# 16-head attentions: the copy of the values' sums out of PSUM on ScalarE instead of VectorE

### Which function is being tuned?

```python
q, k, v = split(norm(x) @ w_qkv)          # 16 heads of 8
q, k = rotary(q), rotary(k)
scores = q @ k.T / sqrt(8)                # 1024 x 1024 a head; causal in the third layer
x = x + (softmax(scores) @ v) @ w_out
```

### What was edited?

The step "finish" moves from VectorE's list to ScalarE's, with the same waits, at the same place of the shared order.

```diff
--- before.py
+++ after.py
@@ -536,6 +536,13 @@
                         q.wait_ge(sem["valued"], number["values", *seconds[j - PROBS][1:4]])
                     e.activation(prob[j % PROBS][:, lo:BANK], banks[n][:, lo:BANK], ACT.Exp,
                                  scale=scale).then_inc(emptied[n], 1)
+                if kind == "finish":
+                    c = step[2]
+                    q.wait_ge(sem["valued"], number[end_of_values[i, c]])
+                    if i:
+                        at, turned = slot["turn_back", i - 1, c]
+                        q.wait_ge(filled[at], turned)
+                    e.copy(ot[:, BANK * c:BANK * (c + 1)], banks[7]).then_inc(sem["finished"], 1)
                 if kind == "turn_o":
                     c = step[2]
                     q.wait_ge(filled[n], use)
@@ -601,13 +608,6 @@
                     e.tensor_copy(high, top[:, :, :]).then_inc(*chain.step())
                     q.wait_ge(*chain.now())
                     e.tensor_tensor(low, top[:, :, :], high.bitcast(F32), ALU.subtract).then_inc(sem["shifted"], 1)
-                if kind == "finish":
-                    c = step[2]
-                    q.wait_ge(sem["valued"], number[end_of_values[i, c]])
-                    if i:
-                        at, turned = slot["turn_back", i - 1, c]
-                        q.wait_ge(filled[at], turned)
-                    e.tensor_copy(ot[:, BANK * c:BANK * (c + 1)], banks[7]).then_inc(sem["finished"], 1)
                 if kind == "turn_back":
                     c = step[2]
                     of_heads = banks[n].rearrange("p (t g w) -> p t g w", t=TPB, g=HEADS_PER_UNIT)
```

### Where does the old version spend its time?

The page is one execution under the profiler, slowest core; times in us unless marked ns, Lnnn a source line. Parts: engine busy times, 40 slices in busy tenths (PEclk is TensorE's granted clock), DMA queues, the critical chain, the costliest instruction groups (busy, mean ns, idle before and its releaser), DMA issues. The chain is left out here.

```text
span 5427.0 us, 142807 instructions
## 1 busy us (share of the span) xinstructions
PE 4945.6 (91%) x59480; PEld 2993.1 (55%) x59480; DVE 4415.0 (81%) x9246; ACT 3591.0 (66%) x6391; POOL 2895.9 (53%) x3375
## 2 busy tenths in 40 slices
PE   5999996999999999999999999999986999978978
PEld 2333333666666666666666666666643555544445
DVE  5899995988888888988888889889944777767655
ACT  1777885777777777777777777777741667645522
POOL 1221002878877877787778777877731111024634
PEclk6999998999999999999999999999985999988989
DMA  0000002000000000000000000000000000000000
GB/s 22 1 1 1 1 1 70 14 8 12 25 14 10 10 25 14 10 10 25 13 10 10 25 14 15 10 10 14 4 3 24 2 2 2 2 15 1 1 1 16
DMA packets 46743, 63.26 MB, mean 12 GB/s; under 512 B 11260, under 2 KB 33602, under 8 KB 45202
## 3 DMA queue, kind: packets, MB, share of 16 engines
q1 hardware_dynamic: 46098, 54.14, 3.3%
HBM read 25.17 MB, written 4.19 MB: 5 GB/s over the span
## 5 line engine op out<-in xcount | busy, mean ns | idle before, releaser
L939 PE MATMUL psum<-b_w_qk,b_xst 128*128 128x512 f32 x1536 | 808.8, 609 | 11.1 <-DVE b_cross L1220 9.8
L1369 POOL TENSOR_TENSOR x<-x,b_norm 128x512 f32<-128x512 f32 x576 | 593.2, 1044 | 407.8 <-DVE b_norm L1236 407.8
L1015 PE MATMUL psum<-b_w_vo,b_mixed 128*128 128x128 f32 x6144 | 797.2, 278 | 3.5 <-ACT b_mixed L1116 3.3
L1015 PEld LDWEIGHTS psum<-b_w_vo,b_mixed 128*128 128x128 f32 x6144 | 736.9, 192 | 67.3 <-issue 50.2
L587 DVE TENSOR_REDUCE a_top<-psum 128x1 f32<-128x512 f32 x1024 | 637.6, 683 | 89.4 <-PE psum L434 87.5
L537 ACT ACTIVATE a_prob<-psum 128x512 f32<-128x512 f32 x1024 | 556.4, 601 | 136.0 <-PE psum L450 127.9
L1086 ACT ACTIVATE x<-psum 128x512 f32<-128x512 f32 x768 | 465.4, 606 | 156.4 <-DVE b_norm L1228 144.7
L1228 DVE TENSOR_REDUCE b_norm<-x 128x8 f32<-128x512 f32 x768 | 514.0, 672 | 67.2 <-ACT x L1086 63.7
L1116 ACT COPY b_mixed<-psum 128x512 f32<-128x512 f32 x768 | 411.0, 587 | 238.0 <-PE psum L1000 238.0
L1220 DVE TENSOR_TENSOR b_cross<-psum,b_table 128x512 f32<-128x512 f32 x768 | 522.5, 680 | 0.0
L587 DVE TENSOR_REDUCE c_top<-psum 128x1 f32<-128x512 f32 (+3 forms) x768 | 384.2, 552 | 156.2 <-PE psum L434 153.8
(11 more groups left out here) (314 smaller groups left out, 11135.0 us busy)
## 6 DMA issues: line engine op xcount, KB each, us to landing
b_prev<-b_xs_x SPq DMA_DIRECT2D x24, 384.0 KB
b_w_qk<-in_L_ffn_Wqkv SPq DMA_DIRECT2D x6, 1024.0 KB, 7.2
b_shifted_x<-y SPq DMA_DIRECT2D x24, 224.0 KB, 2.5
b_shifted_f<-y SPq DMA_DIRECT2D x24, 224.0 KB, 2.5
b_w_v<-in_L_ffn_Wqkv SPq DMA_DIRECT2D x6, 512.0 KB, 7.4
b_w_o<-in_L_ffn_Wo SPq DMA_DIRECT2D x6, 512.0 KB, 9.2
b_prev<-b_xs_x SPq DMA_DIRECT2D x24, 112.0 KB
x<-in_L_attn_x SPq DMA_DIRECT2D x4, 512.0 KB, 5.9
```

What stands on the lines that cost most here:

```text
L939: e.matmul(banks[n], xst_of(l, b)[:, P * t:P * (t + 1)], w_qk[l % 2][:, BANK * c:BANK * (c + 1)], start=True, stop=True).then_inc(filled[n ...
L1015: made = e.matmul(banks[n][:, 0:D], mixed[:, h, :], w_vo[l % 2][:, h, :], start=h == 0, stop=h == 2 * PAIRS - 1)
L1369: e.tensor_tensor(rh, rh, bcast(norm[i % 2][:, 1, HPC * c:HPC * (c + 1)], 2, LDIM), ALU.mult).then_inc(sem["scaled"], 1)
```

### What were the times without the change?

| | |
|---|---|
| time, median of 3 (lowest to highest) | 5441.41 us (5434.16 to 5448.59) |
| the profiled execution's own time | 5428.46 us |
| its span in the profile | 5427.0 us |
| granted TensorE clock, mean | 0.948 |
| 250 to 450 us (first attention): TensorE, VectorE, ScalarE, GpSimd busy | 184.64, 184.10, 160.19, 32.58 us of 200 |
| 4450 to 4640 us (second attention): the same | 181.60, 144.89, 130.27, 23.48 us of 190 |
| the copy out of bank 7 (L610) | 32 times in each attention, 681 ns median; first attention 164.5 to 870.5 us, second 4214.9 to 4766.3 us |

### What was predicted before the run?

In the first attention VectorE was taken as near its limit, with TensorE's scores waiting for its row maxima. Gains of 13 us (first attention) and 8 us (second), minus 5 us on ScalarE, gave 16 us less: 5425 us, range 5406 to 5443.

### Did it help?

About level: a run takes 0.44% less time than it did.

With both attentions' copies on ScalarE the kernel took 5412.49 us (median of 6, 5406.53 to 5417.47), the kernel before 5435.89 us (5420.1 to 5448.59) beside it: ratio 0.9956, 95% interval 0.9941 to 0.9971, so 23.4 us less. The profiled execution took 5416.59 us, its span was 5415.2 us (5427.0 before), the mean granted clock 0.946 (0.948 before).

What follows compares the result with a forecast made beforehand.

Steps and rivals of the forecast that it cites:

- TensorE's scores wait for the maxima: First attention: VectorE near its limit, maxima 468.1 of 550 us; TensorE's scores wait 40.5 us in all for them.
- The most that could come off: Both attentions: 64 VectorE copies following one another at about 0.60 us, at most 38 us, not all on the path.
- For the first attention: 32 copies leaving VectorE's order of maxima there: 0.4 us each taken, 13 us less.
- For the causal attention: Second attention, TensorE waits less for maxima (10.3 and 5.4 us): 0.25 us for each of 32 copies, 8 us less.
- ScalarE was to give back 5 us: Both attentions: ScalarE's copies stand ahead of exponentials the values' matmuls need soon, giving back perhaps 5 us.
- The strongest way to the other side: ScalarE waits at the copy, holding TensorE up 0.3 us more each: 19 us, 5460 us; slower by over 0.3%: 0.09.
- The sum, 16 us less: Whole kernel: 13 + 8 - 5 = 16 us less, 5425 us.
- the first term: First attention's gain: 0.4 us for each of 32 copies, 13 us less.
- the third: ScalarE's copies in both attentions give back perhaps 5 us, subtracted from the gain.

### Why was the prediction right, and where its sizes were off?

The main cause: a copy of 0.68 us left VectorE's strict order of row maxima, for which TensorE was waiting. Kernel after: 5412.49 us against 5435.89 us, ratio 0.9956 (0.9941 to 0.9971). When one unrelated VectorE instruction of 0.68 us was put at each of the 64 old places, with ScalarE still copying, the whole gain was gone: ratio to the kernel before 1.0001 (0.9991 to 1.0011). By an estimate from the executions' clocks about 16 us of the 23.4 us came off the units themselves, and the rest goes with a higher clock.

Predicted were 5425 us, between 5406 and 5443 us; measured 5412.49 us. Point by point.

- TensorE's scores wait for the maxima, and the copy lies in front of them: right. In the first attention TensorE's stop behind a copy was 0.70 us and became 0.42 us; in the causal attention it was 0.71 us behind one copy of a unit and became 0.35 us, and 0.12 us behind the other and went away. Each unit of two copies became 0.55 us shorter at full clock in the first attention (44.65 to 44.1 us) and 0.6 us in the causal one (33.2 to 32.6 us, of which the two stops make 0.48 us). The most that could come off was put at 38 us; more than half of a stop is there without the copy in the first attention, and half in the causal one.
- For the first attention the prediction took 0.4 us a copy, 13 us: too much. The unit shows 0.28 us a copy, 8.8 us, and the attention became 6.8 us shorter in its trace; with the copy on ScalarE in the first attention alone the ratio was 0.9994 (0.9979 to 1.0008). The prediction read a stop of 0.70 us behind one copy as the whole copy, and supposed that other places had less. But 25 of the 27 copies from 187 to 795 us have this stop; what it missed is that 0.42 us of it stay when the copy is gone.
- For the causal attention it took 0.25 us a copy, 8 us, from TensorE's 15.7 us of waits beside 20 copies there. With the copy on ScalarE in that attention alone the ratio was 0.9959 (0.9947 to 0.9972), 22 us. This is the term that was most off, though not for the waits: at full clock it is 0.3 us a copy, 9.6 us in 16 units, near the forecast. What the sum had no term for is the clock. The six executions of that kernel had a mean granted clock of 0.9478, the 29 of the kernel before beside them 0.9428; at the same clock it is 8.3 us faster (an estimate, from 3.6 us more time for each 0.001 less clock among the executions of one kernel).
- ScalarE was to give back 5 us: not seen. With VectorE as busy as before, ScalarE's copies came to nothing (1.0001), whatever they save and cost together. A second ScalarE instruction of this size behind each copy cost nothing in the first attention's units (44.1 us still) and 0.5 us each in the causal one (33.6 us a unit), 0.3% of the time.
- The strongest way to the other side was a ScalarE that waits at the copy for the last values' matmuls and so holds TensorE up: this did not come. In the kernel after ScalarE stood idle in front of 2 of the 64 copies, 1.7 us in all.

The sum, 16 us less, is what the kernel gained at the same clock by the same estimate (16.0 us, give or take 3), and this is in part luck: the first term was 4 us too large and the third took away 5 us that nobody had to pay. The measured 23.4 us are about 7 us more, and the record puts that to a higher clock, for which the prediction had no term.

The difference of the clock is seen in the executions and not only in single traces. Where the causal attention had 0.68 us or more of extra VectorE work at the copy's place the mean clock was 0.9415 to 0.9436: the kernel before 0.9428, with the first attention's copy alone moved 0.9415, with an unrelated VectorE instruction in place of each copy 0.9436, with the copy cut in two halves 0.9432. Where it had none it was 0.9456 to 0.9478: 0.9468 with both copies moved, 0.9478 with the causal one alone, 0.9456 with a second ScalarE instruction behind each copy. The kernels with both copies moved, without and with the unrelated instruction, have no execution in common (0.946 to 0.949 and 0.941 to 0.945), though the first was timed apart from the others, and the one execution of the kernel before beside it whose clock is on record had 0.948. Timed together were the kernel before (0.937 to 0.946) and the one with the causal copy alone moved (0.946 to 0.949). One trace says less: of the causal attention 144.3 us ran at half the clock in the kernel before, 136.6 us in the kernel after and 107.4 us with the causal copy alone moved.

What is not shown: how VectorE's work at that place goes with a lower clock, and whether it does so through TensorE's stops. Eight of the 16 falls in steady units of all traces came behind a stop of TensorE of 0.7 us or more (at 4434.4 us of the kernel before idle for 0.69 us, then 0.51 of full clock for 3.5 us), the others did not, stops of 0.7 us at 4549.9 and 4617.8 us had none behind them, and the number of falls differed between the traces of three kernels that have the same stops there (6, 1 and 4). With each copy of the causal attention cut in two halves and two maxima between them nothing moved (ratio 1.0003, 0.999 to 1.0017), but this made two stops of 0.43 us where one of 0.70 us had been, and so does not decide it.

"TensorE: Matmul & The Clock Gate" of the Trainium skill, in its section on psum-queue depth-cycling, describes short idle times between groups of matmuls, while PSUM banks are cycled, that make the clock go back and forth between its two levels; the stop of 0.69 us for a bank and the fall behind it agree with that in kind, and no run here proves that the one caused the other. "Perfetto Trace Analysis" of the Trainium skill, section "Optimizing Scalar/DVE Operations", says that moving work to ScalarE can pay where VectorE is saturated, and that VectorE has the larger fixed cost on PSUM (about 125 against 51 ns). In this case it paid as well in the causal attention, where VectorE was busy for 447.35 of 637.40 us. The copies agree with the second statement in direction alone, 681 ns on VectorE and 592 to 602 ns on ScalarE.

### What carries over to other kernels?

Price a moved instruction over a whole period of the schedule at full clock, and ask how much of the stop behind it would be there without it: 0.3 of its 0.68 us is what a copy in front of a ring of three banks cost here, though the stop behind it was 0.70 us. Before giving another engine work, ask how much more it would bear at that very place; a doubled instruction shows it (none of 0.6 us paid in one attention, 0.5 us in the other). And where the bottleneck is TensorE with small stops, compare the mean granted clock of many executions before explaining the last few microseconds; a single trace can have six falls or one.

### What did the runs show of the hardware that was not expected?

- The granted clock fell from 2.4 to 1.2 GHz in the middle of an attention in which TensorE was over 90% busy. The falls in 4237 to 4689 us lasted about 3.4, 7, 10, 14 or 24 us. Before 8 of the 16 in steady units TensorE had stood idle for 0.7 us or more (0.89 us once, in the kernel with two ScalarE instructions at each place); before the others its stops were 0.15 to 0.44 us.
- The mean granted clock of an execution differed with the kernel as well as from execution to execution: 0.937 to 0.946 in 29 executions of the kernel before, 0.946 to 0.949 in six, timed with them, of the kernel with the causal attention's copy alone on ScalarE. Each 0.001 less goes with about 3.6 us more among the executions of one kernel.
- An instruction's duration is not what it takes from its engine's order: VectorE's copy of 681 ns was followed by the next start after 0.60 us, ScalarE's of 630 ns after 0.47 us (4566.48 to 4566.95 us in the kernel after).
- The same row maximum over 128x512 float32 took nearly as long from PSUM as from SBUF in VectorE's order: the next start came 598 ns after one from PSUM and 593 ns after one from SBUF (medians).
